# Ternary quantization of the two FFN weights moved from ahead of the first FFN into its loops

## The diff under test

The stand-alone quantization pass goes; only the absolute sums stay ahead of the first FFN. Input chunks are now 256 columns of 8 row blocks (1 MB by one DMA, in runs of 1 KB in DRAM, where they were runs of 4 KB). In the first group of the first sequence, hooks in the loops quantize one W1 slice or one W2 quarter straight into the SBUF slot from which TensorE reads it, and store it to DRAM from there for the later FFNs: W1 slices 0 and 1 ahead of stage 1, slice `fs + 1` at the head of iteration `fs`; W2 quarters 0 and 1 at the end of stage 1 (with 3 input buffers), quarters 2 and 3 at the heads of stage 2's iterations 1 and 2 (`late`, with 1 input buffer). The closing of W2's absolute sum moves to slice 6 of stage 1. The load of x for the second group no longer waits for all of the quantization, but for the two input buffers that lie in its place. Loads of later phases that overwrite `aw` or `amid` wait for the stores. In the diff, removed code is shown only in part.

```diff
-        QSEM2 = [["dQa", "dQb"], ["dQc", "dQd"], ["dQe", "dQf"], ["dQg", "dQh"]]
-        SSEM = ["dSa", "dSb"]
+        QSEM = ["dQa", "dQb", "dQc", "dQd"]
         QBUF = [qin2a[:, 2, :], qin2b[:, 2, :]]
...
         STG = [stg2a[:, 6, :], stg2b[:, 7, :]]
-        T2B = i32t2.bitcast(BF16).reshape([128, 8, 2048])[:, 6, :]
         qin_free = [("sV", 1), G0, G0, G0]
-        stg_free = [G0, G0]
+        SSEM = ["dSa", "dSb", "dSc", "dSd"]
         pend_writes = []
+        NW2R = 8
+        NFQ2 = F // 1024
+        w1mark = [G0] * FS
+        w2mark = [G0] * 4
+        w1slot_free = [[G0], [G0]]
+        w2slot_free = [[G0], [G0]]
+        stage1_done = [G0] * (FS + 1)
+        stage2_done = [G0] * 5
+        ssem_i = [0]
...
         def flush_write():
             if pend_writes:
-                dst, ssrc, si, sv, tag = pend_writes.pop(0)
-                w.dma("sync", dst, ssrc, SSEM[si], wait=[("sV", sv)])
-                stg_free[si] = w.g(SSEM[si])
+                dst, ssrc, sv, tag = pend_writes.pop(0)
+                si = ssem_i[0] % 4
+                ssem_i[0] += 1
+                w.dma("sync", dst, ssrc, SSEM[si], wait=[sv])
                 if tag is not None:
                     done = [w.g(s) for s in SSEM]
+                    kind, idx = tag
+                    if kind == 0:
+                        gates["w1q"][idx] = done
+                        w1slot_free[idx % 2] = done
+                    else:
+                        gates["w2q"][idx] = done
+                        w2slot_free[idx % 2] = done
+
+        def q_load(src_ap, bi, k, extra=None):
+            w.dma("sync", QBUF[bi].rearrange("p (c s) -> p c s", s=256),
+                  src_ap, QSEM[bi], wait=[qin_free[bi]] + (extra or []))
+            return w.g(QSEM[bi])
+
+        def w1_src(fs, h):
+            return w1t_t.ap()[:, fs * 512 + h * 256:fs * 512 + (h + 1) * 256]\
+                .rearrange("(c p) s -> p c s", p=128)
+
+        def w2_src(dq, fq):
+            return w2t_t.ap()[fq * 1024:(fq + 1) * 1024,
+                              dq * 256:(dq + 1) * 256]\
+                .rearrange("(c p) s -> p c s", p=128)
+
...
+        def gamma_chunk(mat, src_ap, bi, extra=None):
+            qv = q_load(src_ap, bi, 0)
+            k = gcount[0]
+            gcount[0] += 1
+            ws = [qv] + ([extra] if extra is not None else [])
+            w.op("scalar", lambda e, k=k, bi=bi: e.activation(
+                sqs[:], QBUF[bi][:, 0:1024], ACTF.Abs,
+                accum_out=gp[:, 2 * k:2 * k + 1]), wait=ws)
+            w.op("scalar", lambda e, k=k, bi=bi: e.activation(
+                sqs[:], QBUF[bi][:, 1024:2048], ACTF.Abs,
+                accum_out=gp[:, 2 * k + 1:2 * k + 2]))
             qin_free[bi] = w.g("sS")
 
-        def gamma_finish(mat, nk):
+        def gamma_finish(mat):
...
+        def quant_passes(mat, bi, si, qv, target, tgate):
             ig = invg[:, mat:mat + 1]
+            sa, sb = si % 2, (si + 1) % 2
+            w.op("vector", lambda e, bi=bi, sa=sa, ig=ig: e.tensor_scalar(
+                STG[sa], QBUF[bi], ig, 0.5, ALU.mult, ALU.is_ge), wait=[qv])
+            w.op("vector", lambda e, bi=bi, sb=sb, ig=ig: e.tensor_scalar(
+                STG[sb], QBUF[bi], ig, -0.5, ALU.mult, ALU.is_le))
             qin_free[bi] = w.g("sV")
+            shp = target
+            w.op("vector", lambda e, sa=sa, sb=sb, shp=shp: e.tensor_tensor(
+                shp, STG[sa].rearrange("p (c s) -> p c s", s=256),
+                STG[sb].rearrange("p (c s) -> p c s", s=256), ALU.subtract),
+                wait=tgate)
+            return w.g("sV")
+        def quant_w1_slice(fs):
+            sl = fs % 2
+            for h in range(2):
+                bi = (2 * fs + h) % NQB
+                qv = q_load(w1_src(fs, h), bi, 0)
+                target = w1b[:, sl, :, h * 256:(h + 1) * 256]
+                tg = list(w1slot_free[sl]) + [stage1_done[max(0, fs - 1)]]
+                sv = quant_passes(0, bi, (2 * fs + h) % 2, qv, target, tg)
+                dst = w1q_t.ap()[fs, :, :, h * 256:(h + 1) * 256]
+                pend_writes.append((dst, target, sv,
+                                    (0, fs) if h == 1 else None))
+            w1mark[fs] = w.g("sV")
+            while len(pend_writes) > 2:
                 flush_write()
+        def quant_w2_unit(dq, gate_extra, late=False):
             while pend_writes:
                 flush_write()
+            sl = dq % 2
+            slot = w2s[:, WA] if sl == 0 else w2s[:, 0]
+            for fq in range(NFQ2):
+                if late:
+                    bi = 0
+                else:
+                    bi = [0, 2, 3][fq % 3] if NQB == 4 else 0
+                qv = q_load(w2_src(dq, fq), bi, 0)
+                target = slot[:, fq * NW2R:(fq + 1) * NW2R, :]
+                tg = list(w2slot_free[sl]) + (gate_extra if fq == 0 else [])
+                sv = quant_passes(1, bi, fq % 2, qv, target, tg)
+                dst = w2q_t.ap()[dq, :, fq * NW2R:(fq + 1) * NW2R, :]
+                pend_writes.append((dst, target, sv,
+                                    (1, dq) if fq == NFQ2 - 1 else None))
+            w2mark[dq] = w.g("sV")
+            while len(pend_writes) > 2:
+                flush_write()
+        def quant_pre():
+            for fs in range(FS):
+                for h in range(2):
+                    gamma_chunk(0, w1_src(fs, h), (2 * fs + h) % NQB)
+            gamma_finish(0)
+            g1mm = w.g("sT")
+            for dq in range(4):
+                for fq in range(NFQ2):
+                    gamma_chunk(1, w2_src(dq, fq), (4 * dq + fq) % NQB,
+                                extra=g1mm if dq == 0 and fq == 0 else None)
+            quant_w1_slice(0)
+            quant_w1_slice(1)
+        def quant_fs_hook(fs):
+            if 1 <= fs <= FS - 2:
+                quant_w1_slice(fs + 1)
+            if fs == FS - 2:
+                gamma_finish(1)
+            if fs == FS:
+                while pend_writes:
+                    flush_write()
+                alldS = [w.g(s) for s in SSEM]
+                ga = [qin_free[1], ("dQb", w.c["dQb"]), ("sS", w.c["sS"])]
+                quant_w2_unit(0, ga)
+                quant_w2_unit(1, [stage1_done[FS]] + alldS)
+        def quant_dq_hook(dq):
+            if dq == 1:
+                quant_w2_unit(2, [stage2_done[0]], late=True)
+            elif dq == 2:
+                quant_w2_unit(3, [stage2_done[1]], late=True)
+            elif dq == 4:
+                while pend_writes:
+                    flush_write()
+                qdone = [w.g(s) for s in SSEM] + [w.g("sV")]
+                gates["w2q"] = [qdone] * 4
+                gates["qext"] = [w.g("sV"), w.g("sS")]
+                gates["aw2"] = qdone
...
             src = x[s, g * GT:(g + 1) * GT, :].rearrange("(t p) d -> p t d", p=128)
+            extra = list(gates["qext"]) if g >= 1 else []
+            if s == 0 and g == 1 and NQB == 4 and not gates["qext"]:
+                extra = [qin_free[2], qin_free[3],
+                         ("dQc", w.c["dQc"]), ("dQd", w.c["dQd"])]
             w.dma("sync", stream[:, g * TPG:(g + 1) * TPG, :], src, "dX",
-                  wait=[gates["store"][g % 2]] + (gates["qext"] if g >= 1 else []))
+                  wait=[gates["store"][g % 2]] + extra)
             return w.g("dX")
...
+                startup = (fs_hook is not None and g == 0)
                 for fs in range(FS):
                     sl = fs % 2
-                    wsem = "dG" if wq_queue == "gpsimd" else (
-                        "dW1a" if sl == 0 else "dW1b")
-                    if fs_hook is not None and g == 0 and fs == max(0, FS - 4):
-                        fs_hook()
-                    w.dma(wq_queue, w1b[:, sl], w1q_t.ap()[fs], wsem,
-                          wait=[gates["w1"][sl]] + gates["w1q"][fs])
-                    wv = w.g(wsem)
+                    if startup:
+                        fs_hook(fs)
+                        wv = w1mark[fs]
+                    else:
+                        wsem = "dW1a" if sl == 0 else "dW1b"
+                        w.dma("sync", w1b[:, sl], w1q_t.ap()[fs], wsem,
+                              wait=[gates["w1"][sl]] + gates["w1q"][fs]
+                              + gates["aw2"])
+                        wv = w.g(wsem)
                     for fj in range(4):
                         fc = fs * 4 + fj
...
                 for dq in range(4):
-                    if dq % 2 == 0:
-                        buf = w2s[:, WA]
-                        bg = [gates["w2"][0]]
+                    buf = w2s[:, WA] if dq % 2 == 0 else w2s[:, 0]
+                    if startup:
+                        dq_hook(dq)
+                        wv = w2mark[dq]
                     else:
-                        buf = w2s[:, 0]
-                        bg = [gates["w2"][1], gates["w1"][0], gates["w1"][1]]
-                    wsem = "dG" if wq_queue == "gpsimd" else (
```

(101 more changed lines are left out.)

## The program it belongs to

```python
# x: (16, 2048, 1024) f32;  W1: (4096, 1024), W2: (1024, 4096), w_q/w_k/w_v: (1024, 1024), all f32
def _quantize(W):
    gamma = jnp.mean(jnp.abs(W))
    return jnp.clip(jnp.round(W / (gamma + EPS)), -1.0, 1.0)
def ffn(x):
    h = relu(einsum('bsd,fd->bsf', x, _quantize(W1)) + b1)
    return einsum('bsf,df->bsd', h, _quantize(W2)) + b2
x = x + 0.5 * ffn(layernorm(x))
x = x + attention(layernorm(x), w_q, w_k, w_v)      # causal, one head of 1024
x = x + 0.5 * ffn(layernorm(x))
```

## The kernel as it stood

| quantity | value |
|---|---|
| time of 3 runs: median (lowest to highest) | 3413.44 us (3413.27 to 3700.42) |
| profiled execution: its own time, and span of its slowest core (core 5) | 3417.02 us, 3415.2 us |
| PE, DVE, ACT busy over the span | 2680.0, 823.2, 646.1 us |
| 55 to 103 us: PE / DVE / ACT busy, DMA share, GB/s | 0.00 / 0.00 / 32.95 us, 0.97, 303 |
| 150 to 265 us | 51.98 / 64.04 / 21.09 us, 0.83, 262 |
| 396 to 437 us | 10.16 / 11.32 / 9.42 us, 0.64, 211 |
| 437 to 555 us | 117.11 / 13.30 / 0.25 us, 0.10, 37 |
| first group, stage 1: PE's waits for `aw<-w1q` | 63.0 us in 2 times, the longest 59.4 us |
| `DVE stream<-pY,stream`, 128x256, one | 425 ns |

### Profiler output for the unedited kernel

One profiled execution on the slowest core, in us unless ns is written; L12 is line 12 of the kernel. 1 busy time (PEld: TensorE's weight loads), 2 busy tenths in 40 slices (PEclk: granted clock), 3 DMA queues, 4 the chain that ended last, 5 costly groups with the idle time before them and its releaser, 6 DMA issues.

```text
span 3415.2 us, 41636 instructions; the slowest of 8 cores (3394.1 to 3415.2 us)
## 1 busy us (share of the span) xinstructions
PE 2680.0 (78%) x16308; PEld 1580.8 (46%) x16308; DVE 823.2 (24%) x1279; ACT 646.1 (19%) x1125; POOL 13.0 (0%) x22
## 2 busy tenths in 40 slices
PE   0048188998976567997998998999886576999998
PEld 0023075476432233475476466468332232467466
DVE  2154322212222222221212222221412322221110
ACT  5513002112111212211111111220221212220100
POOL 0000000000000000000000000000000000000000
PEclk7579598998987788998999999999898788999999
DMA  6987710213100000223212131120310000121221
GB/s 205 301 274 224 229 50 35 90 72 53 25 1 1 0 1 38 87 75 124 72 77 99 62 136 50 55 93 27 54 21 1 0 0 25 62 87 65 97 87 75
DMA packets 72922, 267.10 MB, mean 78 GB/s; under 512 B 4898, under 2 KB 29731, under 8 KB 60452
## 3 DMA queue, kind: packets, MB, share of 16 engines
q1 hardware_dynamic: 64772, 235.08, 19.8%
q0 software_dynamic: 7968, 29.36, 3.6%
HBM read 243.45 MB, written 33.55 MB: 81 GB/s over the span
## 4 chain that ended last, share of the span: by engine, by line
PE 72%; DMA 9%; DVE 7%; ACT 7%; issue 3%; SPq 1%; DVEq 0%; ACTq 0%
PE pY L489 26%; PE pA L430 16%; PE pT L430 7%; PE pY L674 5%; PE pA L611 5%; PE pA L550 3%; PE pA L593 3%; PE pA L572 3%; DVE ssum L318 2%; ACT amid L373 2%; DMA stream<-w1t 2%; DMA stream<-w2t 2%; PE pY L494 2%; DMA stream<-x 1%; DMA w2q<-amid 1%
## 5 line engine op out<-in xcount | busy, mean ns | idle before, releaser
L489 PE MATMUL pY<-aw,abig 128*128 128x256 bf16 x8192 | 950.7, 275 | 118.1 <-DMA aw<-w2q 82.1
L489 PEld LDWEIGHTS pY<-aw,abig 128*128 128x128 bf16 x8192 | 786.6, 98 | 244.3 <-issue 121.6
L430 PE MATMUL pA<-amid,aw 128*128 128x512 bf16 x2816 | 640.4, 387 | 103.4 <-DMA aw<-w1q 92.1
L430 PEld LDWEIGHTS pA<-amid,aw 128*128 128x128 bf16 x2816 | 279.4, 99 | 448.9 <-issue 129.2
L674 PE MATMUL pY<-abig,aw 128*128 128x512 bf16 x544 | 186.2, 499 | 173.4 <-ACT aw L666 155.9
L499 DVE SCALAR_TENSOR_TENSOR stream<-pY,stream 128x256 f32<-128x256 f32 x256 | 108.7, 425 | 862.6 <-PE pY L494 862.3
L430 PE MATMUL pT<-amid,aw 128*128 128x512 bf16 x1280 | 289.3, 379 | 0.0
L452 ACT ACTIVATE abig<-pA,b1r_sb 128x512 bf16<-128x512 f32 x198 | 136.4, 689 | 593.8 <-PE pA L430 590.6
L447 DVE TENSOR_SCALAR abig<-pA,b1r_sb 128x512 bf16<-128x512 f32 x154 | 115.6, 751 | 469.9 <-PE pA L430 467.2
L611 PE MATMUL pA<-abig,aw 128*128 128x512 bf16 (+3 forms) x640 | 156.6, 412 | 85.5 <-DVE stream L683 39.8
L321 ACT ACTIVATE sqs<-stream 128x1024 bf16<-128x1024 f32 x96 | 101.5, 1058 | 583.6 <-DVE stream L499 479.3
(11 more groups left out here) (68 smaller groups left out, 1175.0 us busy)
## 6 DMA issues: line engine op xcount, KB each, us to landing
aw<-w1q SPq DMA_DIRECT2D x56, 1024.0 KB, 5.0
aw<-w2q SPq DMA_DIRECT2D x28, 2048.0 KB, 7.8
stream<-x SPq DMA_DIRECT2D x4, 4096.0 KB, 16.6
stream<-w1t SPq DMA_DIRECT2D x32, 512.0 KB, 10.5
stream<-w2t SPq DMA_DIRECT2D x32, 512.0 KB, 7.8
out<-stream SPq DMA_DIRECT2D x4, 4096.0 KB, 13.0
amid<-w1t SPq DMA_DIRECT2D x16, 512.0 KB, 7.7
aw<-w1t SPq DMA_DIRECT2D x16, 512.0 KB, 9.2
```

The costliest lines, as they stand in the source:

```text
L430: w.op("tensor", lambda e, stat=stat, bk=bk, ci=ci, hf=hf: e.matmul(bk[:], stat, xlng[:, 0, ci, hf * 512:(hf + 1) * 512], start=(ci == 0), ...
L489: w.op("tensor", lambda e, stat=stat, bank=bank, buf=buf, fc=fc: e.matmul(bank[:, 0:256], stat, buf[:, fc, :], start=(fc == 0), stop=False ...
```

## Forecast, written ahead of the run

The first group was taken as bound by the quantization stream before. Stage 1 ending at 278 us plus stage 2's 235 (122 tiles, 105 idle, 8 clock) gives 513 instead of 555: 3413 - 42 = about 3371 us, 80% range 3335 to 3410.

## Timing with the edit

The edit saved 0.69% of the run time.

The changed kernel takes 3394.95 us (median of 18 runs) against 3416.92 us for the kernel before (18 runs). The ratio is 0.9931, 95% interval 0.9914 to 0.9949: about 23.6 us faster (0.0069 x 3417; by the interval 17 to 29). The forecast was 42 us.

The account below looks back on a forecast made before the run.

Parts of the forecast that it names:

- Stage 1 of a slice hides VectorE's passes; eight slices take about 115 us: First group, stage 1: a slice's matmuls take 13.8 us and hide VectorE's 7.7 us of passes; eight slices from 163 to 278.
- Stage 1 was done at about 345 us and ends 67 us earlier, at 278: First group: TensorE's stage 1 ended at about 345 us before; starting 13 us behind the sums, it ends at about 278.
- The absolute sums stay as they are, since runs of 1 KB hardly cost more: Ahead of the first FFN: DMA-bound sums stay at 150 us; a stretch with short runs moved 312 GB/s at full share, against 327.
- Stage 2 waits 13 us for its first quarter, then 42 for x and its sums: Stage 2's start: first quarter ready 13 us behind stage 1; x leaves at +29, lands +51, summed +63; 55 us idle in all.
- 25 us idle in each of the two late quarters: Stage 2, quantizing quarters 2 and 3: four chunks take 32 us, TensorE has 7.6 us of tiles; 25 us idle, twice.
- Stage 2 takes 235 us and ends at 513: First group, stage 2: 122 us of tiles, 105 idle and some 8 for the clock; ends at 513 us instead of 555.
- 42 us less in all: Whole kernel: 3413 us before, less 42 from the earlier end of the first group's stage 2, gives about 3371 us.
- The rest is unchanged: Everything after the first group's stage 2 was taken to keep its time, so the 42 us gain reaches the kernel's end.
- The way to the other side: 1 KB runs read at half rate: sums 95 us more, late chunks 30, about 3496 us; slower by over 2% got 0.06.

## Afterwards

### Why the prediction came out right in its range and too large in its gain

The forecast was 3371 us, 42 less than before; about 23.6 less were measured, inside the stated range. The first group runs in two stages, W1 and then the four quarters of W2. In stage 2 TensorE leaves each row tile in one of two PSUM banks, and VectorE drains the banks.

The main cause of the small gain: quantizing W1 inside stage 1 ended that stage 41.4 us earlier (331.7 to 290.3 us, medians of the cores), and the 74 to 86 us for which TensorE had then waited for W2 were gone; but stage 2 now stood still by itself. From the end of stage 1 to the last drain it took 226.9 us for 122 us of matmuls. VectorE's program had the second W2 quarter, the sums over x, and later a W2 quarter each twice ahead of the drains, and TensorE stood still for 84.5 us in three pauses and 15.2 us ahead of stage 2. With those blocks moved between the drains or later, the first quarter freed of its wait for ScalarE, and the bytes loaded, the passes and the stores unchanged, stage 2 took 154.5 us and the kernel 3316 to 3318 us (two runs), 73 to 75 less than the changed one. What made the gain itself (the earlier stage 1, the wait for W2 gone) is read from the two traces; no run isolated it.

Point by point:

- "Stage 1 of a slice hides VectorE's passes; eight slices take about 115 us": right. First to last result is 111.2 us, TensorE busy 90% of it. In this stage ScalarE alone takes TensorE's results, so no drain stands behind VectorE's passes.
- "Stage 1 was done at about 345 us and ends 67 us earlier, at 278": wrong on both sides. In the kernel before its last result is at 331.7 us (333.1 on the slowest core), in the changed one at 290.3. The 12 us at that end are those by which the sums end behind the 150 us that the forecast started from; the 345 didn't enter the forecast time.
- "The absolute sums stay as they are, since runs of 1 KB hardly cost more": wrong, a mis-sized term. They end 9.9 us later. With runs of 4 KB put back in the sums alone they end at 149.1 us instead of 162.4 and the kernel is about 11 us faster. The step that failed took the 312 GB/s at full share of a stretch mixed of 4 KB loads and 512 B stores as the rate of short loads. At a full share the 1 KB loads moved 297 GB/s, the 4 KB loads 329 in the same window.
- "Stage 2 waits 13 us for its first quarter, then 42 for x and its sums": right in the sum, 15.2 and 39.4 us. Inside it two sizes cancel: on the slowest core x left 33 us behind stage 1, not 29, and took 17.3 us to land, not 22. The mechanism is partly confirmed apart: with the sums over x moved to quarter 3 the longest pause was 24.6 us, because the second quarter stands there too; with the wait of the first W2 chunk for ScalarE taken out the 15.2 us went, and no more.
- "25 us idle in each of the two late quarters": right, 45.1 us in both. With the four chunks put between the drains, each quarter went from 55 us to 35.1 and 37.4, and the kernel was 34 us faster.
- "Stage 2 takes 235 us and ends at 513": 226.9 us, ending at 517.2. It began 12.3 us late and was 8.1 us short, so that the end is only 4.2 us off is partly luck.
- "42 us less in all": about 23.6 measured, and this is where the forecast was off. The new end of stage 2 was set against 555 us, which is the slowest core of the kernel before (its cores ended it at 536.7 to 554.7); the median core was there at 545.5. That is 9.5 us of the miss. The end of stage 2 came 4.2 us later than worked out: 42 - 9.5 - 4.2 = 28.3. By the end of the kernel the medians are only 21.4 apart.
- "The rest is unchanged": nearly. Of the 28.3 us, 25.9 are left when the second-last group of the kernel is done, and 22.6 at the first result of the last one. Between the two lies the load of `w1q`, which varies between the cores of both kernels (15.3 to 18.3 us before, median 16.5; 14.8 to 20.0 after, median 17.8). That is 1 us or so; where the rest went stays open.
- The way to the other side (short loads at half the rate, about 3496 us) didn't come: the 1 KB loads cost 10 to 18% of the rate (297 against 329 GB/s, 264 against 321), not half.

### What to carry to other kernels

Before moving work into a loop, look which engine frees the loop's buffers there: the W1 passes on VectorE hid in stage 1, where ScalarE emptied PSUM, and the W2 passes didn't in stage 2, where VectorE did. (That the engine makes this difference between the stages is read from the traces; no run exchanged the two.) When VectorE drains two PSUM banks, a block longer than two tiles of matmuls (7.6 us here) in front of a drain stops TensorE by about the difference (28.8 us of block, 22.4 of pause); cut it into chunks and put one behind every second drain. Look also at what the block is made of: here nearly half of it was waiting for reloads of a single buffer.

Clearing one block can uncover the next: with the sums over x out of the way, the second quarter's quantization held the same drain, and the pause fell only from 39.4 to 24.6 us. Chunks between the drains, the first W2 chunk without its wait and the later sums ended stage 2 36.6, 15.0 and 14.6 us earlier, each alone, 66.2 in sum; together, and with quarter 1 in chunks, it was 72.3.

And compare a computed end with the same core, or with the median core, of the kernel before: the slowest one is late by itself, here by 9.2 us.

### What the runs showed of the hardware

- Four DMAs of 1 MB in flight on one core, all cores busy, DMA share 0.97 to 1.01: 329 GB/s with runs of 4 KB in DRAM, 297 with 1 KB (103 to 145 us), 321 and 264 earlier (55 to 103 us). The Trainium skill, "DMA: Bandwidth & Descriptors", section Specifications, gives 512 B as the least transfer for line rate; read as "no loss above it", the trace doesn't agree for these loads, in which the rows that a chunk touches changed with the run length.
- A block on VectorE holds everything behind it, also what is long ready: in the changed kernel, two finished PSUM tiles waited from 387 to 408 us. By the Trainium skill, "PSUM — Partial Sum Buffer", section Engine vs sequencer instructions, the queues of VectorE and ScalarE are strict first in, first out; the trace agrees (the drains came at 408.25 us, right behind the last pass, although VectorE had stood idle for 5.44 us before it, waiting for a load).
- The 4 MB load of x took 17.29 us in the changed kernel's first group and 28.51 before, where a 2 MB load of `w2q` ran beside it from 399 to 413 us and another from 414 on, and the core moved 299 GB/s in all.
